# Feed-forward of a macaron layer: dense over all experts, or in sorted blocks of 128 slots

### Which function is being tuned?

```python
logits = x @ gate_w.T ; scores = softmax(logits)
topk_w, topk_idx = top_k(scores, 4) ; topk_w = topk_w / sum(topk_w)
combine[token, topk_idx] = topk_w                 # 0 for the other 12 experts
g, u = einsum("th,ehi->tei", x, w_gate), einsum("th,ehi->tei", x, w_up)
y = einsum("tei,eih->th", silu(g) * u * combine, w_down)
y = y + (silu(x @ sw_gate) * (x @ sw_up)) @ sw_down
x = x + 0.5 * y                                   # before and after the attention
```

### What does the change do?

The routed part no longer runs over all tokens and experts. The 4 x 1024 assignments (token, expert) are sorted by expert, each expert's share is filled up to a multiple of 128 slots, and 47 blocks of 128 slots, each of one expert (`BLOCKS`, the most that can occur), are worked through one after the other; unused blocks are computed too.

- Ranking: after `choose`, VectorE and TensorE make each assignment's slot from prefix sums over tokens (`ranks`, `counts`, `scan`, `slots`), two one-hot tables per choice (`one_hot`), a matmul of these that gives the token of each slot (`table`, `indices`: `gidx`), the expert of each block (`expert_of_block`: `eoff`), and the slots of each token (`pidx`).
- The normalized rows are stored to DRAM (`rows_out`); POOL gathers 128 of them per block by index (`gather`, four buffers).
- A block: two transposes, gate and up in two matmuls of 352 columns with the slots as the stationary side, silu, product, two transposes, down in two matmuls of 256 columns, copy, store to DRAM in slot order (`rows_back`). The expert's weights are addressed by an offset that TensorE reads into registers (`offsets`).
- After all 47 blocks are stored POOL gathers, for each group of 128 tokens and each of the four choices, the results by slot (32 gathers into `y4`), and VectorE adds them to x with the token's weights (`expert_sum`).
- The shared expert stays as it was, 6 steps; its order with the ranking is written out anew. The weights of an expert lie together (`w_ex`), and their loads stand behind the store of the normalized rows. On POOL the memset of `back` and the powers of attention's layer norm now follow `ffn_ge`. `front` and `back` become one tensor, since the weights of all experts lie there at once.

```diff
+INNER = INTER // 2
+EXPERT = KB * 2 * INTER + 2 * H
+BLOCKS = TOPK * TOK // P + E - 1
+RANKS = TOPK * TB
...
+        wex = big[:, 0:E * EXPERT]
+        y4 = cut(0, TB * TOPK * H).rearrange("p (n k d) -> p n k d", n=TB, k=TOPK)
+
+        def low_cut(off, n):
+            return big[:, E * EXPERT + off:E * EXPERT + off + n]
...
+            shared_loads(sy)
+            rows_out(sy, 0)
+            expert_loads(sy, 0, E)
...
+            sy.wait_ge(att_zero, 1)
+            sy.dma_start(t_img.rearrange("s q x -> (s q x)").rearrange("(p x) -> p x", p=P), inv[:, 0:BN * IMAGE * 16 // P])\
+                .then_inc(s_scr, 16)
+            for h in range(2):
+                sy.dma_start(wqkv[:, h, :, :, :], a["wqkv"][h]).then_inc(s_w[h], 16)
+            rows_back(sy, 0)
...
+            expert_loads(sy, 14, E)
+            rows_out(sy, 1)
+            expert_loads(sy, 0, 14)
+            rows_back(sy, 1)
...
+        def rows_out(sy, f):
+            for q in range(4):
+                sy.wait_ge(ln_rows, (8 * f + q + 1) * 2)
+                sy.dma_start(xn_scr[f][2 * q * P:2 * (q + 1) * P].rearrange("(n p) d -> p n d", p=P), xn[:, 2 * q:2 * q + 2, :])\
+                    .then_inc(s_xn, 16)
+
+        def rows_back(sy, f):
+            for j in range(BLOCKS):
+                sy.wait_ge(*b_out.of(f, j + 1))
+                sy.dma_start(y_scr[f][j * P:(j + 1) * P], ob[:, j % 4, :]).then_inc(s_sc[j % 4], 16)
...
+            def table():
+                free(TABLE)
+                for k in range(TOPK):
+                    te.wait_ge(*rk_a.of(f, 2 * (k + 1)))
+                    te.wait_ge(*rk_b.of(f, k + 1))
+                    for n in range(TB):
+                        r = k * TB + n
+                        t = te.matmul(bank[pair_of(TABLE)][:, 0:BLOCKS], hotA[k][:, n, :], hotB[:, r, :], start=(r == 0),
+                                      stop=(r == RANKS - 1))
+                t.then_inc(rk_tab.sem, 1)
...
+            def rows_T(j):
+                te.wait_ge(s_g[j % 4], 16 * stored(f, j, j % 4))
+                if j < 2:
+                    te.wait_ge(*rk_idx.of(f, 1))
+                else:
+                    te.wait_ge(*b_xc.of(f, j - 1))
+                for k in range(KB):
+                    t = te.transpose(bank[j % 2][:, k * P:(k + 1) * P], xg[:, j % 4, k * P:(k + 1) * P], ident[:, :])
+                t.then_inc(b_xt.sem, 1)
+
+            def block_up(j, at):
+                te.wait_ge(*b_xc.of(f, j + 1))
+                if j < 2:
+                    te.wait_ge(*sh_act.of(f, NS))
+                    te.wait_ge(s_we, 32 + 64 * f)
+                else:
+                    te.wait_ge(*b_act.of(f, j - 1))
+                for k in range(KB):
+                    t = te.matmul(bank[2 + j % 2][:, 0:2 * INTER], xgT[:, j % 2, k, :],
+                                  big[:, bass.ds(at + k * 2 * INTER, 2 * INTER)], start=(k == 0), stop=(k == KB - 1))
+                t.then_inc(b_up.sem, 1)
+
+            def act_T(j):
+                te.wait_ge(*b_act.of(f, j + 1))
+                if j < 2:
+                    te.wait_ge(*sh_sum.of(f, j + 1))
+                else:
+                    te.wait_ge(*b_ac.of(f, j - 1))
+                for i in range(2):
+                    t = te.transpose(bank[4 + j % 2][0:INNER, i * P:(i + 1) * P], act[:, j % 2, i * INNER:(i + 1) * INNER],
+                                     ident[:, :])
+                t.then_inc(b_at.sem, 1)
+
+            def block_down(j, at):
+                te.wait_ge(*b_ac.of(f, j + 1))
+                if j < 2:
+                    te.wait_ge(*sh_sum.of(f, j + 3))
+                else:
+                    te.wait_ge(*b_out.of(f, j - 1))
+                for i in range(2):
+                    t = te.matmul(bank[6 + j % 2][:, 0:H], aT[0:INNER, j % 2, i, :],
+                                  big[0:INNER, bass.ds(at + KB * 2 * INTER + i * H, H)], start=(i == 0), stop=(i == 1))
+                t.then_inc(b_dn.sem, 1)
...
+            up(0)
+            up(1)
+            up(2)
+            down(0)
+            up(3)
+            ranks()
+            down(1)
+            up(4)
+            down(2)
+            table()
+            up(5)
+            down(3)
+            te.wait_ge(*rk_eo.of(f, 1))
+            at = offsets(0, 24)
+            down(4)
+            rows_T(0)
+            rows_T(1)
+            down(5)
+            for i in range(BLOCKS + 2):
+                if i == 20:
+                    at += offsets(24, BLOCKS)
+                if i < BLOCKS:
+                    block_up(i, at[i])
+                if 1 <= i <= BLOCKS:
+                    act_T(i - 1)
+                if i >= 2:
+                    block_down(i - 2, at[i - 2])
+                if i + 2 < BLOCKS:
+                    rows_T(i + 2)
...
+            def rows_copy(j):
+                se.wait_ge(*b_xt.of(f, j + 1))
+                if j >= 2:
+                    se.wait_ge(*b_up.of(f, j - 1))
+                se.copy(xgT[:, j % 2, :, :].rearrange("p k t -> p (k t)"), bank[j % 2][:, 0:KB * P]).then_inc(b_xc.sem, 1)
+
+            def block_silu(j):
+                se.wait_ge(*b_up.of(f, j + 1))
+                if j >= 2:
+                    se.wait_ge(*b_act.of(f, j - 1))
+                se.activation(sil[:, j % 2, :], bank[2 + j % 2][:, 0:INTER], ACT.Silu).then_inc(b_sl.sem, 1)
...
+            def one_hot(k):
+                ve.wait_ge(router, done + 27)
+                ve.tensor_tensor(hotB[:, k * TB:(k + 1) * TB, :], iota[:, 0:BLOCKS].unsqueeze(1).to_broadcast([P, TB, BLOCKS]),
+                                 place4[:, 2, k * TB:(k + 1) * TB].unsqueeze(2).to_broadcast([P, TB, BLOCKS]), ALU.is_equal)\
+                    .then_inc(rk_a.sem, 1)
...
+            def block_act(j):
+                ve.wait_ge(*b_sl.of(f, j + 1))
+                if j >= 2:
+                    ve.wait_ge(*b_at.of(f, j - 1))
+                ve.tensor_tensor(act[:, j % 2, :], sil[:, j % 2, :], bank[2 + j % 2][:, INTER:2 * INTER], ALU.mult)\
+                    .then_inc(b_act.sem, 1)
+
+            def act_copy(j):
+                ve.wait_ge(*b_at.of(f, j + 1))
+                if j >= 2:
+                    ve.wait_ge(*b_dn.of(f, j - 1))
+                ve.tensor_copy(aT[0:INNER, j % 2, :, :].rearrange("p i t -> p (i t)"), bank[4 + j % 2][0:INNER, 0:2 * P])\
+                    .then_inc(b_ac.sem, 1)
+
+            def out_copy(j):
+                ve.wait_ge(*b_dn.of(f, j + 1))
+                if j >= 4:
+                    ve.wait_ge(s_sc[j % 4], 16 * stored(f, j - 4, j % 4))
+                ve.tensor_copy(ob[:, j % 4, :], bank[6 + j % 2][:, 0:H]).then_inc(b_out.sem, 1)
+
+            def expert_sum(q):
+                ve.wait_ge(s_y[q], 128 * (f + 1))
+                ve.wait_ge(router, done + ROUTER)
+                ve.wait_ge(*sh_sum.of(f, 4))
+                at = q * 6
+                for k in range(TOPK):
+                    for i in range(2):
+                        n = 2 * q + i
+                        if k:
+                            ve.wait_ge(*y_sum.of(f, at + 2 * (k - 1) + i + 1))
+                        m = ve.scalar_tensor_tensor(x[:, n, :], y4[:, n, k, :], wk[:, k * TB + n:k * TB + n + 1], x[:, n, :],
+                                                    ALU.mult, ALU.add)
+                        if k < TOPK - 1:
+                            m.then_inc(y_sum.sem, 1)
+                m.then_inc(x_up, 1)
...
+            compare(0, E // 2)
             act_of(1)
-            softmax()
-            compare(0, E // 2)
+            compare(E // 2, E)
             act_of(2)
-            compare(E // 2, E)
+            choose()
+            counts()
             act_of(3)
-            choose()
+            scan()
+            slots()
+            one_hot(0)
+            one_hot(1)
+            one_hot(2)
+            one_hot(3)
+            expert_of_block()
             act_of(4)
-            combine()
+            sum_rows(0)
+            sum_rows(1)
+            indices()
             act_of(5)
-            act_of(6)
-            for s in range(TURN, NS):
-                act_of(s)
-                weigh(s - 1)
-                if s == half_done[0] + 2:
-                    for q in range(2):
-                        sum_rows(q)
-                        if f == 0:
-                            layernorm_rows(ve, 1, q)
-                if f == 0 and s == half_done[0] + 3:
-                    layernorm_out(ve, 1, 0)
-                    layernorm_out(ve, 1, 1)
-            weigh(NS - 1)
+            weights_of()
             sum_rows(2)
+            sum_rows(3)
+            for i in range(BLOCKS + 2):
+                if i < BLOCKS:
+                    block_act(i)
+                if 1 <= i <= BLOCKS:
+                    act_copy(i - 1)
+                if i >= 2:
+                    out_copy(i - 2)
+            for q in range(4):
+                expert_sum(q)
+                if f == 0:
```

(34 more changed lines are left out.)

449 lines of the change are left out of this document (272 added, 177 removed).

### What did one profiled run look like?

The page is one execution under the profiler, slowest core; times in us unless marked ns, Lnnn a source line. Parts: engine busy times, 40 slices in busy tenths (PEclk is TensorE's granted clock), DMA queues, the critical chain, the costliest instruction groups (busy, mean ns, idle before and its releaser), DMA issues.

```text
span 1722.7 us, 26951 instructions
## 1 busy us (share of the span) xinstructions
PE 1572.6 (91%) x9328; PEld 1151.8 (67%) x9328; DVE 1007.9 (59%) x1663; ACT 785.1 (46%) x2409; POOL 502.2 (29%) x802
## 2 busy tenths in 40 slices
PE   7999998777998999999999899899787899999999
PEld 4565564365777777787777777777666776555555
DVE  4222232766888888889889888878656213322222
...
GB/s 273 57 49 54 51 49 55 21 14 39 30 38 52 63 17 52 65 27 42 61 29 29 76 37 46 39 53 27 42 69 112 43 134 229 39 49 55 50 49 55
DMA packets 131926, 102.11 MB, mean 59 GB/s; under 512 B 58224, under 2 KB 112304, under 8 KB 130512
## 3 DMA queue, kind: packets, MB, share of 16 engines
...
## 4 chain that ended last, share of the span: by engine, by line
PE 72%; DVE 9%; POOL 5%; issue 5%; ACT 4%; DMA 4%; SPq 0%; DVEq 0%; POOLq 0%; ACTq 0%
PE proj L403 11%; PE proj L929 8%; PE chain L428 5%; PE tree L428 5%; PE tree L1053 5%; PE low L1053 5%; PE gates L403 5%; PE low L403 5%; DVE front L2498 4%; PE proj L975 2%; PE tree L1122 2%; POOL prodw L3232 2%; PE chain L1139 2%; PE tree L1097 2%; PE proj L1185 2%
## 5 line engine op out<-in xcount | busy, mean ns | idle before, releaser
L2498 DVE SCALAR_TENSOR_TENSOR front<-proj,pall,front 128x1022 f32<-128x1022 f32 x129 | 164.4, 1275 | 15.9 <-ACT front L1779 9.8
L3218 POOL TENSOR_TENSOR front<-front 128x512 f32<-128x512 f32 (+6 forms) x112 | 60.0, 536 | 385.8 <-PE low L1053 137.7
L929 PE MATMUL proj<-xT,wqkv 128*128 128x512 f32 x344 | 159.4, 607 | 6.8 <-DVE front L2498 6.1
L2654 DVE TENSOR_TENSOR KQ<-KQ,front 128x1024 f32<-128x1024 f32 x112 | 149.4, 1334 | 17.8 <-PE low L1053 12.2
L619 DVE TENSOR_TENSOR front<-proj,front 128x512 f32<-128x512 f32 (+1 forms) x52 | 35.9, 691 | 200.0 <-issue 162.2
L3220 POOL TENSOR_TENSOR front<-front 128x512 f32<-128x512 f32 x112 | 145.0, 1295 | 0.0
L1053 PE MATMUL tree<-KQ,front 128*128 128x128 f32 x896 | 127.3, 287 | 9.9 <-issue 7.3
L1053 PE MATMUL low<-KQ,front 128*128 128x128 f32 x896 | 124.5, 282 | 10.2 <-POOL front L3220 4.7
L477 ACT ACTIVATE front<-proj 128x512 f32<-128x512 f32 (+1 forms) x52 | 31.0, 597 | 221.6 <-PE proj L403 221.5
L619 DVE TENSOR_TENSOR front<-low,front 128x512 f32<-128x512 f32 (+1 forms) x48 | 33.2, 691 | 165.2 <-issue 149.8
L477 ACT ACTIVATE front<-gates 128x512 f32<-128x512 f32 (+1 forms) x48 | 28.6, 597 | 214.1 <-PE gates L403 214.1
...
## 6 DMA issues: line engine op xcount, KB each, us to landing
front<-ct_scr SPq DMA_DIRECT2D x32, 256.0 KB, 3.4
...
```

Of the source, the lines that this page charges most:

```text
L929: m = te.matmul(place(h, j)[:, b, :], wqkv[:, h % 2, j, k, :], xT[:, k, b * T:(b + 1) * T], start=(k == 0), stop=(k == KB - 1))
L2498: ve.scalar_tensor_tensor(conv[:, :, d:T], place(h, j)[:, :, 0:T - d], pall[:, h, 4 * j + 3 - d:4 * j + 4 - d], conv[:, :, d:T], ALU.mult, ...
L2654: ve.tensor_tensor(kr, kr, dl, ALU.mult).then_inc(mkq.sem, 1)
L3218: ge.tensor_tensor(dec[:, to:to + M], d[:, :, 0], d[:, :, 1], ALU.mult).then_inc(mdec.sem, 1)
```

### What were the times without the change?

| | us |
|---|---|
| median of three runs | 1720.4 (1719.8 to 1720.8) |
| span of the profiled execution | 1722.7 |
| first feed-forward, start to attention's first matmul | 0 to 290.6 |
| attention | 290.6 to about 1440 |
| second feed-forward | about 1440 to 1722.7 |

### What was expected?

TensorE's 44 routed steps, 227 us per feed-forward, were the bound. Feed-forward terms summed to 256.6 against 277.3 and 247.4 against 272.4; 1722.7 - 45.7 - 2.3 = 1674.7, so 1675 us, range 1620 to 1770.

### Faster or slower?

Change in run time: -4.6%.

Beside runs of the kernel before at 1720.59 us (median of 4, 1719.84 to 1725.4) the changed kernel takes **1642.14 us** (median of 4, 1638.54 to 1645.36): ratio 0.954, 95% interval 0.952 to 0.956, faster. 1675 us were forecast, range 1620 to 1770. The profiled execution took 1639.33 us, its span is 1637.5 against 1722.7.

The account below looks back on a forecast made before the run.

Parts of the forecast that it names:

- Block: Loop over 47 blocks: 2.7 us each, 126.9 in all; bounded below by 2.57 of TensorE work, above by 3.5.
- Offsets: Reading the 47 weight offsets into TensorE's registers: between nothing and 11 us, 4 us taken per feed-forward.
- rival 3: Block loop slower than 2.7: 3.5 with offsets uncovered (1750 us), or lower clock (1910); chance 0.13, 0.03 the clock.
- Prologue: Normalized rows to block 0, ranking sharing TensorE with shared steps: 54 us, plus 1 in the first feed-forward.
- the last eight matmuls of the index table, 2.8: End of the ranking, in the prologue: these matmuls behind POOL's product were to add 2.8 us.
- c = 1.5: Cost of one indirect DMA on POOL's queue, 1.5 us; 32 bare result gathers make 48 us per feed-forward.
- Rival 1: Dear gathers: 64 lie bare, gain gone at c = 2.2, 1784 us at 2.9; chance 0.25.
- rival 2: Cheap gathers, c = 0.8 or less: 1630 us, 1594 at the lowest bound; chance 0.12.
- They come out as soon as c passes 2.7: Block loop: the 47 gathers into blocks, 71 us of POOL, stay hidden under TensorE's 127 up to that cost.
- Drain and store: Behind the last block's start: 2.5 us through it and 2.8 for its store to DRAM.
- Tail: After the last result gather: 17.4 us to the first attention matmul; 9.2 in the second feed-forward.
- Attention is untouched: Attention: only scratch zeroing and the first two weight loads move earlier on SyncE; no time change counted.

Follow-up runs that it names:

- e5: Changed kernel with each of the 32 result gathers fetching 64 rows instead of 128: 1.20 us per gather instead of 1.25, span 1637.4 us.
- e12: Changed kernel with each gather of a block's rows issued twice, the second into a spare buffer, both awaited by TensorE: period 3.03 us, span 1690.1 us.
- e4: Kernel before, with one POOL memset ahead of the first head's substitution in the attention: second turn 64.0 us, whole attention 1155.5 us.
- e9: Changed kernel with POOL's memset and first layer-norm powers moved earlier, and POOL's copy awaiting VectorE's 8-column operation: second turn 62.1 us, attention 1152.6.
- e11: Changed kernel unaltered, timed and profiled again: 1633.83 to 1640.71 us in six runs, ratio to before 0.951, attention 1150.4 us.

### Why the prediction came out as it did

- **The mechanism was right.** TensorE's routed steps were the bound, blocks replaced 227 us by 117 at the full clock, and two thirds of the 110 shed came back ahead of and behind them, where three quarters of 100 were forecast: the stretches outside grew from 277.3 - 227 = 50 to 242.4 - 117.3 = 125 us in the first feed-forward and from 45 to 115 in the second. The difference is the 34.9 and 39.8. The profiled span is 39.5 us below the forecast one (1677.0). Of that, blocks and offsets are 27.1, gathers 12.3, the attention 12.2 and the drain 4.5; the longer prologue takes back 14.9 and the later start 1.7. That the prologue was off the other way brought the number nearer to the forecast, which was luck, and the 12.2 of the attention were in none of its terms.
- **Block, 2.7 taken, 2.49 measured.** Below the stated lower bound of 2.57: four transposes take 0.11 each, not the 0.13 of the earlier trace rows; there too the next matmul began 0.88 us after the first of the eight, 0.11 each, and the 1.04 counts the end of the last, under which the next already ran. With almost no stall to pay for, blocks and offsets together gave 27 us in two feed-forwards, 19 of them by the blocks: the largest error.
- **Offsets, 4 us taken, 0.4 to 0.5 measured.** The 24 reads ahead of the first block leave no gap (TensorE busy for 12.44 of 12.44 us from 65.20); the 23 in the loop lengthen one period from 2.49 to 2.80 or 2.90, and the next by 0.1. The low end was the truth; the 3.5 us block of rival 3 is out.
- **Prologue, 54 taken, 61 to 63 measured.** The step that failed is "the last eight matmuls of the index table, 2.8": it took only the last group to lie bare behind VectorE's one-hot rows, at the full clock. The table's 32 matmuls (64 records) ran almost wholly at half of it, one group behind the other, 13.7 us in the first feed-forward, and ended 50.2 us after the rows where the sum has 42.7; the sixth up-step behind them took 5.3 instead of 3.43 for the same reason. With TensorE kept busy the prologue is 56.0 and 57.4, so the rest of the chain was sized within 1 to 3.4. The prediction named a fallen clock only for the loop.
- **Gathers, c = 1.5 taken, 1.25 measured, 1.29 to 1.32 with the slow ones beside VectorE's sums:** 12 us less in both. e5 shows that neither rows nor bytes set it, so the choice of a row of POOL's fixed price as the nearest, rather than of a transfer, was the right one; that twice this row came near was luck, as no row stood for the factor of two. Rival 1 (2.2 and more) and rival 2 (0.8 and less) are out. The Trainium skill, DMA: Bandwidth & Descriptors, Anatomy of one DMA — SWDGE (gpsimd) path, gives 2.0 us and the bytes at 436 GB/s, an estimate of 2.3 us for 128 KB, and says that most of it is the receipt at the end. The trace has half a us more: the last gather begins at 1627.86, the sums that wait for it at 1630.67, 2.81 later. The receipt cannot be told apart in it. A next gather could begin after 1.25, so the latencies were not paid one after another, the case for which the prediction had a loss.
- **The cover of the block gathers.** "They come out as soon as c passes 2.7" put the limit on POOL's issue. e12 shows that the landings bind before it, at 1.48; the cover held under both, with 1.0 us to spare and not the 1.2 that the issue leaves.
- **Drain and store, 5.3 taken, 3.0:** the store of 128 KB lands 1.7 us after its issue (median of 94), where 2.8 was taken from a store of 256 KB, and 1.3 were left for the way through the last block, where 2.5 was taken.
- **Tail, 17.4 and 9.2 taken, 18.0 and 8.7.** Its order was right to the step: VectorE stood for 18.74 us until the memset was over.
- **"Attention is untouched", 0 taken, 12.2 gained.** Its instructions are untouched, its timing is not. 5.4 of the 12.2 are the second turn, whose cause e4 and the 14 profiles together make plain. Ten profiles of the changed kernel and of variants with the same attention code lie between 1147.5 and 1157.5, two of them of the very same kernel 2.9 apart, so a spread of 10 us needs no change of the attention. Of the remaining 6.8 the largest part is turn 15, 65.1 us before and 59.3 after; the ten profiles have 59.3 to 65.0 for it. The kernel before stands at 1159.75 in its only profile here; how much of the 6.8 is the luck of that execution stays open.
- **What a measurement can tell.** The prediction took 0.2% from three times of the kernel before. Eleven more of it, timed beside e9 to e11, lie between 1713.32 and 1728.78, so single times differ by up to 0.9%; the gain of 4.6% is far outside that.
